# Decoder layer: two buffers for the transposed probabilities, and another order of work on every engine

**Profiler page.** The page is one execution under the profiler, slowest core; times in us unless marked ns, Lnnn a source line. Parts: engine busy times, 40 slices in busy tenths (PEclk is TensorE's granted clock), DMA queues, the critical chain, the costliest instruction groups (busy, mean ns, idle before and its releaser), DMA issues.

```text
span 2186.0 us, 55834 instructions
## 1 busy us (share of the span) xinstructions
PE 2121.0 (97%) x18368; PEld 1864.6 (85%) x18368; DVE 1574.8 (72%) x5700; ACT 1331.5 (61%) x3990; POOL 393.2 (18%) x630
## 2 busy tenths in 40 slices
PE   4899999999999999999999999999999999999986
PEld 3688888888888888888888888888888888888875
DVE  3477777777777777777777777777777777777764
ACT  5666666656666656666656666656666656666642
POOL 3211121111112111112111112111112111112111
PEclk9899999999999999999999999999999999999998
DMA  4100000000000000000000000000000000000000
GB/s 133 41 14 15 15 8 17 17 17 11 16 8 17 17 17 10 17 8 17 17 17 10 17 8 17 17 17 10 17 8 17 17 17 10 17 8 17 14 6 10
DMA packets 48599, 38.47 MB, mean 18 GB/s; under 512 B 19504, under 2 KB 46512, under 8 KB 48560
## 3 DMA queue, kind: packets, MB, share of 16 engines
q1 hardware_dynamic: 48560, 37.96, 6.1%
HBM read 29.56 MB, written 8.39 MB: 17 GB/s over the span
## 4 chain that ended last, share of the span: by engine, by line
PE 95%; DVE 1%; ACT 1%; DMA 1%; POOL 1%; issue 1%; SPq 0%; POOLq 0%; DVEq 0%; ACTq 0%
PE gen L375 21%; PE gen L377 18%; PE gen L376 18%; PE s_ps L509 10%; PE z_ps L543 7%; PE pt_ps L522 3%; PE gen L439 3%; PE gen L457 3%; PE gen L470 3%; PE z_ps L545 3%; PE pt_ps L523 3%; PE pt_ps L527 2%; PE gen L466 2%; PE gen L481 1%; PE gen L434 1%
## 5 line engine op out<-in xcount | busy, mean ns | idle before, releaser
L679 ACT ACTIVATE SM<-SM,least 128x128 f32<-128x128 f32 (+1 forms) x1024 | 452.9, 446 | 142.0 <-DVE least L975 141.9
L975 DVE CUSTOM_DVE_ANT_0 SM<-s_ps,causal 128x128 f32<-128x128 f32 (+1 forms) x1024 | 312.5, 352 | 111.3 <-PE s_ps L509 105.6
L615 ACT ACTIVATE PT<-pt_ps 128x512 f32<-128x512 f32 (+1 forms) x512 | 237.7, 485 | 207.8 <-PE pt_ps L523 161.5
L988 DVE TENSOR_SCALAR SM<-SM,total 128x128 f32<-128x128 f32 (+1 forms) x1024 | 274.5, 332 | 9.1
L1157 POOL TENSOR_TENSOR H_lo<-G,H_hi 128x256 fp32r<-128x256 f32 x192 | 142.1, 753 | 620.7 <-ACT H_hi L615 620.7
L509 PE MATMUL s_ps<-KT,QT 64*128 64x128 f32 (+1 forms) x2048 | 238.5, 351 | 4.3 <-DVE least L975 3.5
L1133 POOL TENSOR_TENSOR var<-moments,eps 128x2 f32<-128x2 f32 x96 | 18.7, 195 | 1054.3 <-DVE moments L847 1054.3
L679 ACT ACTIVATION_READ_ACCUMULATOR SM<-SM,least 128x1 f32 x1024 | 195.3, 191 | 0.0
L543 PE MATMUL z_ps<-PT,Vt 128*64 128x256 f32 x1024 | 170.4, 407 | 6.2 <-ACT PT L615 6.2
L509 PEld LDWEIGHTS s_ps<-KT,QT 64*128 64x128 f32 x2048 | 135.0, 187 | 43.2 <-issue 28.6
L984 DVE RECIPROCAL total<-total 128x4 f32<-128x4 f32 x256 | 44.4, 173 | 163.6 <-ACT SM L679 159.3
(11 more groups left out here) (176 smaller groups left out, 6611.8 us busy)
## 6 DMA issues: line engine op xcount, KB each, us to landing
xT_in<-in_xT SPq DMA_DIRECT2D x32, 256.0 KB, 2.8
x_in<-in_x SPq DMA_DIRECT2D x32, 256.0 KB, 2.8
out<-XN SPq DMA_DIRECT2D x32, 256.0 KB, 2.2
ctx_in<-in_ctxT SPq DMA_DIRECT2D x32, 77.0 KB, 2.4
mask_in<-in_maskT SPq DMA_DIRECT2D x32, 77.0 KB, 2.6
QX<-in_wq SPq DMA_DIRECT2D x1, 512.0 KB, 4.6
QP<-in_wq SPq DMA_DIRECT2D x1, 512.0 KB, 5.4
xwk<-in_xwkv SPq DMA_DIRECT2D x1, 512.0 KB, 5.5
```

Of the source, the lines that this page charges most:

```text
L615: return act.activation(o, i, ACT.Copy)
L679: ins = act.activation(part, part, ACT.Exp, scale=-1.0, bias=least[:, i % 2, n:n + 1], accum_out=total[:, i % 2, n:n + 1])
L975: ins = dve.tensor_tensor_reduce(SM[:, i % 2, at:at + keys], s_ps[h][:, t * P:t * P + keys], causal[:, S - keys:S], -SCALE, -3 * NEG, ALU. ...
L988: ins = dve.tensor_scalar(part, part, total[:, i % 2, n:n + 1], None, ALU.mult)
```

**Timings so far.**

| what | before |
|---|---|
| time, median of 3 | 2188.42 us |
| time of the profiled execution | 2187.84 us |
| its span | 2186.0 us |
| granted TensorE clock, mean | 0.992 |
| TensorE products busy | 2121.0 us, 97% |
| VectorE busy | 1574.8 us, 72% |
| ScalarE busy | 1331.5 us, 61% |
| GpSimd busy | 393.2 us, 18% |
| DMA, mean | 18 GB/s |

**Computes.**

```python
q = jnp.einsum('bsd,dhe->bshe', resid, W_Q)          # 16 heads of 64, two for each group
k = jnp.einsum('bsd,dge->bsge', resid, W_K)
v = jnp.einsum('bsd,dge->bsge', resid, W_V)
scores = jnp.einsum('bqgre,bkge->bgrqk', q, k) / jnp.sqrt(jnp.float32(D_HEAD))
scores = jnp.where(causal_mask, jnp.float32(-1000000.0), scores)
probs = jax.nn.softmax(scores, axis=-1)
z = jnp.einsum('bgrqk,bkge->bqgre', probs, v)
out = jnp.einsum('bshe,ehd->bsd', z, W_out) + b_out
...
x = _layernorm(x + _L0_attn_ref(x, ...), axis=-1)
x = _layernorm(x + _L0_xattn_ref(x, ctx_1024, ...), axis=-1)
x = _layernorm(x + _L0_ffn_ref(x, ...), axis=-1)
```

**Change tried.** PT becomes two buffers, taken in turn by the pairs, and the copy for pair i waits for values(i - 2) rather than values(i - 1). The lists of TensorE, ScalarE, VectorE and GpSimd and the order of the banks are new: values of two pairs stand side by side for pairs 0 and 1, 2 and 3, 4 and 5, and blocks of scores, of the context products (SIM) and of values are more often neighbours. The memory set aside for dynamic DMA descriptors is set to 4096. No product is added or removed. The new lists of ScalarE and VectorE, with the same calls in another order, are left out at the "...".

```diff
--- before.py
+++ after.py
@@ -23,9 +23,9 @@
 
 
 ITEMS = [
-    "oXK", "aQ1", "fXOUT", "aV0", "oOUT0", "oOUT1", "fT3", "aV1", "fFFN0", "fFFN1", "aK1", "fFFN2", "aQ2",
-    "oT10", "oT11", "fFFN3", "fFFN4", "fFFN5", "oXQ0", "oXQ1", "oSIM00", "oSIM01", "aQ3", "oSIM10", "oSIM11",
-    "fDOWN1", "oXV", "nK0", "nQ0", "oT200", "oT201", "fDOWN0", "oT210", "oT211", "oXPV0", "oXPV1",
+    "aQ1", "fXOUT", "oXK", "aV0", "aV1", "fT3", "oOUT0", "oOUT1", "fFFN0", "fFFN1", "aK1", "aQ2", "fFFN2",
+    "fFFN3", "oT10", "oT11", "aQ3", "fFFN4", "fFFN5", "oXQ0", "oXQ1", "oSIM00", "oSIM01", "oXV", "oSIM10",
+    "oSIM11", "nQ0", "nK0", "fDOWN1", "oT200", "fDOWN0", "oT201", "oT210", "oT211", "oXPV0", "oXPV1",
 ]
 assert len(ITEMS) % BANKS == 0
 
@@ -191,7 +191,7 @@
         SM = sb("SM", [P, 2, PAIR])
         least = sb("least", [P, 2, 4])
         total = sb("total", [P, 2, 4])
-        PT = sb("PT", [P, PAIR])
+        PT = sb("PT", [P, 2, PAIR])
         Z_s = halves("Z", [P, NP, S])
 
         X = sb("X", [P, T, D])
@@ -540,70 +540,70 @@
                     for h in range(2):
                         v = slice((i // 2 * 2 + h) * E, (i // 2 * 2 + h + 1) * E)
                         rows = slice(h * E, (h + 1) * E)
-                        pe.matmul(z_ps[rows, at:at + S], Vt[:, 0, v], PT[:, h * S:(h + 1) * S],
+                        pe.matmul(z_ps[rows, at:at + S], Vt[:, 0, v], PT[:, i % 2, h * S:(h + 1) * S],
                                   start=True, stop=False)
                         ins = pe.matmul(z_ps[rows, at + P:at + S], Vt[:, 1, v],
-                                        PT[:, 2 * S + h * P:2 * S + (h + 1) * P], start=False, stop=True)
+                                        PT[:, i % 2, 2 * S + h * P:2 * S + (h + 1) * P], start=False, stop=True)
                     ins.then_inc(z_full.sem, 1)
 
-                fill("oXK")
                 scores(0)
                 fill("aQ1")
+                fill("fXOUT")
                 transposed("o", 7)
-                fill("fXOUT")
+                fill("oXK")
+                scores(1)
                 values("o", 7)
-                scores(1)
                 fill("aV0")
+                fill("aV1")
+                scores(2)
+                fill("fT3")
+                transposed("a", 0)
                 fill("oOUT0")
-                transposed("a", 0)
                 fill("oOUT1")
-                fill("fT3")
-                scores(2)
-                fill("aV1")
+                transposed("a", 1)
                 fill("fFFN0")
+                scores(3)
                 fill("fFFN1")
                 fill("aK1")
-                scores(3)
-                transposed("a", 1)
+                fill("aQ2")
                 fill("fFFN2")
+                fill("fFFN3")
+                scores(4)
+                transposed("a", 2)
                 values("a", 0)
-                fill("aQ2")
+                values("a", 1)
                 fill("oT10")
                 fill("oT11")
-                transposed("a", 2)
-                scores(4)
-                fill("fFFN3")
+                fill("aQ3")
+                scores(5)
+                transposed("a", 3)
                 fill("fFFN4")
-                values("a", 1)
                 fill("fFFN5")
                 fill("oXQ0")
                 fill("oXQ1")
-                transposed("a", 3)
-                scores(5)
+                transposed("a", 4)
+                scores(6)
                 fill("oSIM00")
                 values("a", 2)
-                fill("aQ3")
+                values("a", 3)
+                fill("oXV")
                 fill("oSIM10")
-                values("a", 3)
-                scores(6)
-                transposed("a", 4)
-                fill("fDOWN1")
-                fill("oXV")
-                transposed("a", 5)
-                values("a", 4)
-                fill("nK0")
                 scores(7)
                 fill("nQ0")
+                transposed("a", 5)
+                fill("nK0")
+                fill("fDOWN1")
                 fill("oT200")
+                fill("fDOWN0")
                 fill("oT201")
+                values("a", 4)
                 values("a", 5)
-                fill("fDOWN0")
                 transposed("a", 6)
                 fill("oT210")
                 fill("oT211")
                 fill("oXPV0")
+                values("a", 6)
                 fill("oXPV1")
-                values("a", 6)
 
             pe.wait_ge(pool_set.sem, SETS)
             iterations(pe, body)
@@ -685,11 +685,11 @@
                         return
                     batch = b - it.LAG[batch]
                     act.wait_ge(pt_full.sem, pt_full.at(batch, 2 * i + half + 1))
-                    act.wait_ge(z_full.sem, z_full.at(batch, i))
+                    act.wait_ge(z_full.sem, z_full.at(batch, i - 1))
                     if half:
-                        copy(PT[:, 2 * S:PAIR], pt_ps[1][:, 0:2 * P]).then_inc(pt_ready.sem, 1)
+                        copy(PT[:, i % 2, 2 * S:PAIR], pt_ps[1][:, 0:2 * P]).then_inc(pt_ready.sem, 1)
                     else:
-                        copy(PT[:, 0:2 * S], pt_ps[0][:, :]).then_inc(pt_ready.sem, 1)
+                        copy(PT[:, i % 2, 0:2 * S], pt_ps[0][:, :]).then_inc(pt_ready.sem, 1)
 
 
...
@@ -1201,10 +1201,10 @@
                 gated_low(1)
                 gated_low(2)
                 gated_low(3)
+                late()
+                x_low()
                 gated_low(4)
                 gated_low(5)
-                late()
-                x_low()
                 deviation_3()
 
             for z in (ident, causal):
@@ -1249,7 +1249,8 @@
         "xwq": lay(L0_xattn_Wq, 0, 1), "xwkv": lay(L0_xattn_Wkv, 0, 1), "xwo": lay(L0_xattn_Wout, 0, 1),
         "wg": lay(L0_ffn_w_gate, 1, 0), "wu": lay(L0_ffn_w_up, 1, 0), "wd": lay(L0_ffn_w_down, 1, 0),
     }
-    nc = bacc.Bacc("TRN2", target_bir_lowering=False, num_devices=1)
+    nc = bacc.Bacc("TRN2", target_bir_lowering=False, num_devices=1,
+                   dynamic_dma_scratch_size=4096)
     inputs = {f"in_{n}": arrays[n] for n in _ORDER}
     args = [nc.dram_tensor(n, a.shape, mybir.dt.from_np(a.dtype), kind="ExternalInput").ap()
             for n, a in inputs.items()]
```

More of the change, by code:

```diff
@@ L732, in late @@
                             split_weight(n)
+                late(0)
+                exps(0, 0)
                 probs_out("o", 7, 0)
                 split_context()
-                late(0)
-                exps(0, 0)
+                fill("aQ1")
                 probs_out("o", 7, 1)
                 fill("oXK")
-                z_high_out("o", 3)
-                fill("aQ1")
                 exps(0, 1)
@@ L745, in body @@
                 fill("aV0")
+                z_high_out("o", 3)
+                fill("fT3")
+                probs_out("a", 0, 0)
                 exps(1, 1)
-                probs_out("a", 0, 0)
-                fill("fT3")
+                fill("aV1")
                 probs_out("a", 0, 1)
-                fill("aV1")
                 late(2)
                 exps(2, 0)
+                fill("fFFN0")
+                probs_out("a", 1, 0)
                 exps(2, 1)
-                fill("fFFN0")
                 fill("fFFN1")
+                late(3)
+                exps(3, 0)
+                exps(3, 1)
                 fill("aK1")
                 gated_high(0)
+                gated_high(1)
+                fill("aQ2")
                 fill("fFFN2")
-                probs_out("a", 1, 0)
-                gated_high(1)
                 probs_out("a", 1, 1)
+                fill("fFFN3")
                 gated_high(2)
[L763 to L770, removed]
                 gated_high(3)
                 probs_out("a", 2, 0)
+                late(4)
+                exps(4, 0)
                 probs_out("a", 2, 1)
+                exps(4, 1)
+                fill("oT10")
+                fill("oT11")
+                nx_high_out()
+                fill("aQ3")
+                probs_out("a", 3, 0)
                 fill("fFFN4")
                 z_high_out("a", 0)
+                late(5)
+                exps(5, 0)
                 fill("fFFN5")
-                late(4)
-                exps(4, 0)
-                exps(4, 1)
+                probs_out("a", 3, 1)
+                exps(5, 1)
                 fill("oXQ0")
                 fill("oXQ1")
[L782 to L790, removed]
                 late(6)
@@ L793, in body @@
                 probs_out("a", 4, 0)
+                exps(6, 0)
+                fill("oXV")
+                exps(6, 1)
+                gated_high(4)
                 probs_out("a", 4, 1)
+                gated_high(5)
                 context_exps(0)
-                fill("oXV")
                 probs_out("a", 5, 0)
-                exps(6, 0)
                 fill("nK0")
+                z_high_out("a", 1)
+                fill("nQ0")
+                fill("oT200")
+                context_exps(1)
```

(54 more changed lines are left out.)

**Forecast.** TensorE was taken to bound the steady turns. Saving 0.94 us a turn over some 31 turns gives 29 us, less a few for new waits, start and end: about 25 us, so 2163 us, range 2147 to 2182 us.

**Effect.** Change in run time: -1.7%.

The changed kernel takes 2152.82 us, median of four runs (2151.41 to 2153.68), against 2189.3 us for the kernel before in the same session: a ratio of 0.9834, 95% interval 0.9817 to 0.9851, or 36.5 us. The profiled execution has a span of 2150.9 us, against 2186.0 us.

A forecast was written before the change was run, and what follows sets the result against it.

The forecast's parts named there:

- the saving in a turn: TensorE's stream: three narrow groups fewer at 0.28 us each and one inner mode change at about 0.1 us, 0.94 us a turn.
- what the start and the end take back: Outside the steady turns: a few of the 29 us given back for new waits, the start and the end, leaving about 25 us.
- That TensorE bounds the turns: Steady turns: TensorE counted busy for 60.00 of 60.00 us between 1020 and 1080 us, while VectorE and ScalarE have room.
- Inside the blocks: Narrow blocks on TensorE: a lone block of scores lasts 0.85 us, against 0.76 us before its own mode; 0.09 us a group.
- what the neighbours pay outside: Around a narrow group: it begins 0.21 us after the last product, not 0.12; the first product behind takes 0.22, not 0.12.
- The way to the other side: ScalarE or VectorE lists 1.3 us late each turn: about 40 us of waiting, about 2200 us; chance of slower 0.07.

**Why the prediction was right, and which term was too small.**

The kernel was forecast at 2163 us, with a range of 2147 to 2182 us; it takes 2152.8 us. The direction and the mechanism were right, and the gain, forecast at 25 us, is 36.5 us. Two terms were too small, the saving in a turn and what the start and the end take back. They pull opposite ways, and that they partly cancel is luck.

**The cause.** The kernel got faster because TensorE changes its array mode, the tile of the array that its products use, 23 times in a turn instead of 30, and each change holds up its stream. Whole-array products (projections, transposes, context keys) alternate with narrow blocks (scores and SIM in tiles of 64*128; values and the context values, XPV, in tiles of 128*64). A turn, one pass of the loop, falls from 65.70 to 64.27 us, and it did so in all 29 turns in the middle of the run: 29 times 1.43 us are 41.5 us, of which the start and the end give some back. Of the 1.43 us, 0.13 us lie in the down projection and are no price of a change of mode (see the last section).

With the values of the pairs parted again, and nothing else, 17.3 us were lost. With two blocks of scores moved away from their narrow neighbours, and the values left in pairs, 18.3 us were lost. With the second buffer and the values joined in the old order, all other lists as they were, 22.0 us were gained. The second buffer, the looser wait and the other memory layout in the old order made no difference (ratio 1.0007, 0.9997 to 1.0017). What the buffer is for is read from the program and was not run: with one buffer the copy for the second pair can't start before the values of the first are done, so neighbours would have to wait for it.

The Trainium skill, on the page "TensorEngine Tiling (Array Packing)", section "Key Properties", says that changing the tiling mode, not just the tile, drains TensorE. The trace agrees that a change of mode costs time: a block of scores takes 0.85 us before a product of another mode and 0.76 us before one of its own. That a drain is what takes it can't be seen in the trace.

**That TensorE bounds the turns: right.** It was busy for 60.00 of 60 us before and after, and no engine made it wait between 300 and 1900 us in either kernel.

**The sum for a turn: 0.94 us forecast, 1.43 us measured.** I had counted three groups of narrow blocks fewer at 0.28 us each (0.09 us ahead of the group, 0.09 us inside, 0.10 us behind), and one change inside a group at 0.1 us. Inside the blocks 0.37 us was forecast (three times 0.09, and 0.1), and 0.49 us came (scores and SIM 0.16, values and XPV 0.34, rounded), for four block ends fewer. The mis-sized term is what the neighbours pay outside: three times 0.19 us, 0.57 us, was forecast, and 0.94 us measured (projections 0.66, transposes and context keys 0.28). I had priced each group by one that has projections on both sides and then only counted groups. What stands behind a group matters as well.

Outside the blocks the 0.94 us are made up as follows. A projection right behind a group pays 0.10 us in its first product (0.22 us instead of 0.12); a first transpose pays 0.06 us (0.17 instead of 0.11). The new order has five projections right behind a narrow block where there were ten, not three fewer, and one of the five pays only 0.07 us: 0.56 us in all. Three products ahead of a group fewer, at 0.09 us, are 0.28 us. The context keys, which no longer follow values, take 1.84 instead of 1.94 us. Against that, five blocks of transposes stand right behind a group where there were two, 0.17 us. The products of the down projection stand closer, 0.13 us. That makes 0.90 of the 0.94 us; the rest isn't put down to one place.

The count alone doesn't order the variants either: the old order with the pairs joined has 25 changes and takes 65.08 us, the changed one with its scores parted has 26 and takes 64.86 us, with eight and five projections right behind narrow blocks.

**Start and end: right in kind, too small.** The forecast took 0.94 us over some 31 full turns, 29 us, and set about 4 us of them aside for new waits, the start and the end. The trace has 29 equal turns; the span fell by 35.1 us where they saved 41.5 us, so 6.4 us were lost outside them. (Counted over 31 turns, 1.43 us are 44 us, and some 8 us of them were lost against the gain of 36.5 us.) TensorE's waits, all in the first 180 us and the last 120 us, grew from 58.7 to 63.7 us. New are 6.4 us in which scores wait for ScalarE's copy of the keys, and the waits of the transposes for the copy of the probabilities ahead of them grew from 0.6 to 7.1 us, while other waits shrank. The rest of the 6.4 us isn't put down to one place.

**The way to the other side**, lists of ScalarE and VectorE that deliver 1.3 us too late in each turn and make the kernel slower, did not come true: no wait of TensorE shows in the middle of the run.

**What to carry to other kernels.**

Where TensorE is shown busy all the time, read the distances of starts instead: a longer one at each border between array modes is time that an order alone can give back. Price a border by both of its sides and by what stands behind it (here 0.09 us ahead, some 0.10 us at the end of the block, and 0.10 us in a projection or 0.06 us in a transpose behind), and then count borders by kind rather than groups. A buffer that brings nothing in the old order can still be worth its memory where it lets two blocks of one mode stand together; here that use of it is read from the program, not from a run.

**What the runs showed that was not expected.**

The 36 products of the down projection stand 0.118 us apart before and 0.114 us apart after, 0.13 us a turn, with the same operands. With the two buffers alone in the old order they stood 0.118 us apart, so the places in memory don't explain it. With the values joined in the old order one of the two halves went to 0.114 us and the other stayed at 0.118 us; with the scores parted in the new order one half went back to 0.118 us (some 0.06 us of the 0.59 us by which that turn grew), and with the values parted there neither did. It goes with the order of the list; what slows the block stays open.

Transposes of fp32 and projections in fp32r cost nothing at their border. In the changed kernel six transposes begin 0.12 us behind the last projection, and with the first projection behind them they take 0.77 us; six times 0.109 us and 0.118 us, which is what neighbours of their own kind take, are 0.77 us too. The change of mode counts, not the change of type.
